# Macaron block with attention on one core: outputs' transposes at the end of step 0, twelve early maxima, the transposed score issued ahead of its tile of maxima

## The chip, the cores and the metric

The kernel runs on one core of a Trainium2 chip. The metric is the device time of one execution in microseconds (us); lower is better.

## What is computed

```python
x = x + 0.5 * ffn(layernorm(x), w_gate, w_up, w_down)      # silu(gate) * up, int8 weights / 127
qkv = einsum('bne,fe->bnf', layernorm(x), qkv_w) + qkv_b   # 16 heads of 8
scores = einsum('bhnd,bhmd->bhnm', q, k) / sqrt(8)
x = x + einsum('bne,fe->bnf', softmax(scores) @ v, out_w) + out_b
x = x + 0.5 * ffn(layernorm(x), w_gate, w_up, w_down)
```

x is 4 batches x 1024 rows x 128, all float32; the hidden width is 384.

## The kernel before

**Stages.** The first feed-forward runs over 8 blocks of 512 rows (`first_ffn`), with the projection to q, k, v of block n-2 inside block n. Then comes a short lead stage, then the attention in 32 units, then the second feed-forward. Each engine's order is written out by hand; semaphores are the only link between them.

**A unit** u is one group of 4 heads of one batch against 512 queries. It has 8 steps of 128 keys. In each step TensorE issues four pairs, k = 0 to 3. One half of a pair is `scores_b` (L936): a transposed score, keys on partitions, 512 columns, for one head of this unit; it goes to one of three PSUM banks, ps_b0, ps_b1 and ps_m, and ScalarE's exponential (L527) empties that bank. The other half is `scores_a` (L918): half a tile of plain scores of a later unit, three steps ahead. VectorE reduces each such tile (two halves, 1024 columns, bank ps_a0 or ps_a1) to its negated row maxima (L622). The two halves of a pair sit in different halves of the array's rows. After pairs 1 and 3 follows half of the product of probabilities and v of the step before (`pv`, L949); the step 0 of a unit does both halves of the last step of the unit before after its pair 1.

**Waits.** `scores_b` waits for the exponential that last read its bank; `plan_scores` chooses the banks ahead of time, the one longest unused, and `third_blocked` names the positions i = 4s + k at which ps_m may not be used, since a transpose needs it. `scores_a` waits for the reduction before the last one.

**Outputs.** ScalarE copies the finished outputs of unit u-1 out of ps_o (`copy_o`, L514) between its exponentials 1 and 2 of step 0. At the end of step `O_STEP` TensorE transposes them into ps_m (`transpose_o`, L975), and VectorE divides them and writes them out (`write_rows`, L644 and L648).

**Maxima.** In step `M_STEP` = 5, after pair 1, TensorE transposes the 16 columns of maxima of unit u+1 into ps_m (`transpose_max`, L987). VectorE makes two row sets of them (`upper_max`, L631, and `lower_max`, L635) and DMAs bring these into the stack of queries.

**Lead tiles.** The attention needs 22 tiles of maxima before its first step (`lead_max`). Ten of them are made inside blocks 5 to 7 of the first feed-forward, at the places that `EARLY_MAX` lists: (n, place), place 0 being behind the first gate and up product of block n, 1 behind the second, 2 behind the third, 3 behind the projection. The others are made in the lead stage, the last ones with a filler product ahead of each (`fill`, L863). The first lead tile waits for `qk_loaded[0]`, the eight DMAs that load the first group's stacks of q and k (L352 and L356).

Of the kernel before, what the change touches and what calls it, by code (L numbers as in the profile page):

```python
# [27 lines left out]
GH = 4  # L28
# [3 lines left out]
KT = SEQ // P  # L32
STEPS = KT
LEAD = 3
O_STEP = 2
M_STEP = 5


# [24 lines left out]
PART_BLKS = 6  # L63
FILL = 384

EARLY_MAX = {(5, 2): 0, (5, 3): 1, (6, 0): 2, (6, 1): 3, (6, 2): 4, (6, 3): 5, (7, 0): 6, (7, 1): 7, (7, 2): 8, (7, 3): 9}
LEAD_TILES = 2 * (STEPS + LEAD)


# [27 lines left out]
def third_blocked(u, s, k):  # L97


    i = GH * s + k  # L100
    if u == LAST and s >= XT_STEP - 1:
        return True
    return (u > 0 and GH * O_STEP + 2 <= i < GH * O_STEP + 6) or (u < LAST and GH * M_STEP - 1 <= i < GH * M_STEP + 3)


def plan_scores():
# [32 lines left out]
def macaron(nc, x_in, wqkv_t, qk_b, v_b, wo_t, out_b, wg_t, wu_t, wd_t, out):  # L139
    with ExitStack() as ctx:  # L140
# [414 lines left out]
        def _(dve):  # L555
# [61 lines left out]
            def maxima(v, half, s, j, bank=None):  # L617
                if s == 0 and j == 0 and past(v - 1):
                    dve.wait_ge(m_transposed, v - 1)
                a, t = s % 2, s // 2  # L620
                dve.wait_ge(a_ready, 2 * (STEPS * v + s) + j + 1)
                dve.tensor_reduce(nmax[:, half, j, a, t:t + 1], (bank or ps_a[j])[:, :, :], AX.XY, ALU.max,  # L622
                                  negate=True).then_inc(max_done, 1)
# [73 lines left out]
            second_stats(NBLK - 1)  # L697
            for i in range(len(EARLY_MAX) + 1, LEAD_TILES):
                lead_max(i)
                if i == 12:  # L700
                    split_lower(NBLK - 2)
                if i == 16:
                    split_lower(NBLK - 1)
                if i == 16:
                    upper_max(0, 0, 0)
                    lower_max(0, 0)
# [38 lines left out]
            def group(g):  # L745
                last = isinstance(g, int) and g == GROUPS - 1
                for half in range(2):
                    u = 2 * g + half
                    for s in range(STEPS):
                        ahead = s + LEAD < STEPS and not (last and half == 1) or s + LEAD >= STEPS and not last  # L750
                        v, v_half = (u + 1, 1 - half) if s + LEAD < STEPS else (u + 2, half)
                        if s == M_STEP and not (last and half == 1):
                            upper_max(u + 1, g + half, 1 - half)
                            lower_max(u + 1, 1 - half)
                        if ahead:
                            maxima(v, v_half, (s + LEAD) % STEPS, 0)
                            maxima(v, v_half, (s + LEAD) % STEPS, 1)
                        if s == O_STEP and not (isinstance(g, int) and u == 0):
                            write_rows(u - 1, g + half - 1, 1 - half)
                        if tail_step(last, half, s) is not None:  # L760
                            project(tail_step(last, half, s))
# [34 lines left out]
        def _(pe):  # L796
# [51 lines left out]
            def lead_max(i):  # L848
                s, j = i // 2, i % 2
                if i == 0:  # L850
                    pe.wait_ge(qk_loaded[0], 16 * LOADS)
                early = len(EARLY_MAX)
                if i > 0:
                    pe.wait_ge(max_done, i if i < early else i - 1)
                for kh in range(2):
                    scores_a(s // STEPS, 0, s // STEPS, s % STEPS, j, kh, ps_a[1] if i < early else ps_a[j])
# [143 lines left out]
            for n in range(NBLK):  # L1000
                first_ffn(n)
            pe.wait_ge(hid_done, CH * NBLK)
            lead_max(len(EARLY_MAX))
            pe.wait_ge(v_copied, NBLK - 2)
            down(NBLK - 1, NBLK - 1)
            lead_max(len(EARLY_MAX) + 1)
            transpose_xn(2, NBLK - 2)
            lead_max(len(EARLY_MAX) + 2)
            last_qk(NBLK - 2)
            last_v(NBLK - 2)  # L1010
            lead_max(len(EARLY_MAX) + 3)
            lead_max(len(EARLY_MAX) + 4)
            transpose_xn(2, NBLK - 1)
            pe.wait_ge(v_copied, NBLK - 1)
            fill(BLK)
            lead_max(len(EARLY_MAX) + 5)
            last_qk(NBLK - 1)
            lead_max(len(EARLY_MAX) + 6)
            transpose_max(0, 0)
            last_v(NBLK - 1)  # L1020
            lead_max(len(EARLY_MAX) + 7)
            pe.wait_ge(v_copied, NBLK)
            for i in range(len(EARLY_MAX) + 8, LEAD_TILES):
                fill(FILL)
                lead_max(i)
            pe.wait_ge(lower_done, 2 * NBLK)
# [21 lines left out]
            def group(g, c):  # L1048
                last = g == GROUPS - 1
                for half in range(2):  # L1050
                    u = 2 * g + half
                    for s in range(STEPS):
# [12 lines left out]

                        z = tail_step(last, half, s)
                        for k, (j, kh) in enumerate(((0, 0), (0, 1), (1, 0), (1, 1))):
                            rows_max(j, kh)
                            scores_b(u, c, half, s, k)
                            if k == 1:  # L1070
                                if s == M_STEP and u != LAST:
                                    transpose_max(u + 1, 1 - half)
                                pv_behind(u, g, c, s, 0)
# [71 lines left out]
```

## Time and profile before

| | us |
|---|---|
| median of three runs (874.75 to 874.88) | 874.83 |
| the profiled execution | 874.98 |
| its span in the profile | 873.2 |
| TensorE busy | 862.0 |
| VectorE busy | 746.1 |
| ScalarE busy | 631.7 |

Start and end lie 1.8 us outside the span. The page gives busy time by engine and, in its fourth part, the chain of work that ended last. TensorE's busy time here hides short waits, because the modelled ends of its matmuls run on into them; the starts of its weight loads (rows "PEld") show when it really went on. A score or a tile half is one weight load and one matmul.

### The profile page before, as it was taken

Reading aid. Unit: us, or ns where it says so; the run is one execution under the profiler, and the core shown is the slowest. Engines: PE = TensorE matmul, PEld = TensorE weight load, DVE = VectorE, ACT = ScalarE, POOL = GpSimd, SP = SyncE. Lnnn points to the kernel's source line nnn. Section 1 sums busy time; section 2 is a strip of 40 time slices with the busy share of each in tenths; the row PEclk is TensorE's granted clock in tenths of the full one; section 3 lists DMA queues with packets and bytes.
Section 4 is the critical chain, followed back from the end, with each engine's and each line's share of the span. In section 5 each row is a group of like instructions: output and inputs, shape, how many; then the busy total and the mean of one; then the engine's idle time right before and its main releaser. Section 6 shows DMA issues by size and latency. Waiting matters only on the chain.

```text
span 873.2 us, 17877 instructions
## 1 busy us (share of the span) xinstructions
PE 862.0 (99%) x7230; PEld 378.5 (43%) x7230; DVE 746.1 (85%) x977; ACT 631.7 (72%) x1157; POOL 66.6 (8%) x116
## 2 busy tenths in 40 slices
PE   8999999999999999999999999999999999999998
PEld 6665543333333333333333333333333333354665
DVE  4667799999999999999999999999999999945543
ACT  2343248888888888888888888888888888866231
POOL 4765210000000000000000000000000000001100
PEclk9999999999999999999999999999999999999999
DMA  5135332020202020202011110102020200000011
GB/s 147 66 96 179 124 121 51 3 50 2 51 2 50 2 50 3 51 5 48 17 36 26 26 38 15 44 9 50 2 50 2 51 2 2 3 3 1 25 37 36
DMA packets 17389, 34.34 MB, mean 39 GB/s; under 512 B 3212, under 2 KB 10380, under 8 KB 15260
## 3 DMA queue, kind: packets, MB, share of 16 engines
q1 hardware_dynamic: 17308, 33.21, 14.3%
q8 instruction: 57, 0.93, 0.5%
q14 instruction: 24, 0.20, 0.1%
HBM read 19.79 MB, written 12.58 MB: 37 GB/s over the span
## 4 chain that ended last, share of the span: by engine, by line
PE 90%; ACT 4%; SPq 2%; DMA 1%; POOL 1%; DVE 1%; issue 1%; POOLq 0%; DVEq 0%
PE ps_a L918 33%; PE ps_o L949 32%; PE ps_b L936 4%; PE ps_o L822 4%; PE ps_a L809 3%; PE ps_a L813 3%; PE ps_m L975 2%; ACT o_sb L514 2%; ACT probs L527 2%; PE ps_b L839 1%; PE ps_b L809 1%; PE ps_b L813 1%; DMA q_stack<-xn 1%; PE ps_m L805 1%; PE ps_a L1044 1%; PE ps_m L987 1%
## 5 line engine op out<-in xcount | busy, mean ns | idle before, releaser
L622 DVE TENSOR_REDUCE nmax<-ps_a 128x1 f32<-128x1024 f32 x512 | 605.6, 1217 | 16.5 <-PE ps_a L918 14.0
L527 ACT ACTIVATE probs<-ps_b 128x512 f32<-128x512 f32 x739 | 416.8, 597 | 87.5 <-PE ps_b L936 57.4
L918 PE MATMUL ps_a<-k_stack,q_stack 33*128 33x512 f32 x1024 | 363.7, 441 | 0.8
L949 PE MATMUL ps_o<-probs,v_all 128*9 128x256 f32 x4096 | 311.1, 381 | 0.0
L936 PE MATMUL ps_b<-q_stack,k_stack 35*128 35x512 f32 x739 | 305.2, 453 | 2.9 <-ACT probs L527 0.2
L918 PEld LDWEIGHTS ps_a<-k_stack,q_stack 33*128 33x128 f32 x1024 | 152.2, 184 | 206.2 <-DVE nmax L622 147.5
L527 ACT ACTIVATE probs<-ps_m 128x512 f32<-128x512 f32 x285 | 169.8, 596 | 18.8 <-PE ps_m L936 5.3
L936 PEld LDWEIGHTS ps_b<-q_stack,k_stack 35*128 35x128 f32 x739 | 123.4, 184 | 28.7 <-ACT probs L527 26.7
L949 PEld LDWEIGHTS ps_o<-probs,v_all 128*9 128x9 f32 x4096 | 64.0, 88 | 165.7 <-issue 89.3
L936 PE MATMUL ps_m<-q_stack,k_stack 35*128 35x512 f32 x285 | 126.5, 444 | 0.0
L415 POOL TENSOR_SCALAR ln_b<-ln_a 128x4 f32<-128x4 f32 (+1 forms) x18 | 4.2, 232 | 743.0 <-DVE ln_a L573 742.9
L473 ACT ACTIVATE silu<-ps_a 128x512 f32<-128x512 f32 x31 | 18.5, 597 | 48.6 <-PE ps_a L809 48.1
L936 PEld LDWEIGHTS ps_m<-q_stack,k_stack 35*128 35x128 f32 x285 | 52.5, 184 | 1.5 <-issue 1.3
L467 ACT COPY xT<-ps_m 128x512 f32<-128x512 f32 x24 | 14.1, 586 | 49.4 <-PE ps_m L805 49.4
L822 PEld LDWEIGHTS ps_o<-w_down,hid 128*128 128x128 f32 x360 | 42.3, 192 | 6.9 <-issue 6.5
L822 PE MATMUL ps_o<-w_down,hid 128*128 128x128 f32 x360 | 42.9, 276 | 0.0
L598 DVE TENSOR_TENSOR hid<-ps_a,silu 128x512 f32<-128x512 f32 x31 | 21.4, 690 | 24.7 <-PE ps_a L813 19.8
L809 PE MATMUL ps_a<-xT,w_gate 128*128 128x512 f32 x62 | 32.3, 602 | 1.0 <-ACT xT L467 0.8
L813 PE MATMUL ps_a<-xT,w_up 128*128 128x512 f32 x62 | 31.7, 592 | 0.0
L603 DVE SCALAR_TENSOR_TENSOR x<-ps_o,x 128x512 f32<-128x512 f32 x15 | 10.4, 692 | 23.7 <-PE ps_o L822 23.7
L424 POOL TENSOR_SCALAR xn<-x,mean,rstd 128x128 f32<-128x128 f32 x62 | 27.0, 449 | 2.4 <-DMA q_stack<-xn 0.8
L590 DVE BATCH_NORM_STATS2 stats<-x 128x6 f32<-128x128 f32 x96 | 20.9, 280 | 4.5 <-DMA x<-x_in 4.0
(74 smaller groups left out, 421.9 us busy)
## 6 DMA issues: line engine op xcount, KB each, us to landing
q_stack<-q_halves_scratch SPq DMA_DIRECT2D x64, 128.0 KB
k_stack<-k_halves_scratch SPq DMA_DIRECT2D x64, 128.0 KB
k_halves_scratch<-parts SPq DMA_DIRECT2D x9, 512.0 KB, 3.9
q_halves_scratch<-parts SPq DMA_DIRECT2D x14, 256.0 KB, 2.5
q_stack<-m_rows SPq DMA_DIRECT2D x128, 4.0 KB
out<-x SPq DMA_DIRECT2D x7, 256.0 KB, 2.3
k_halves_scratch<-parts SPq DMA_DIRECT2D x3, 256.0 KB, 3.1
k_halves_scratch<-parts SPq DMA_DIRECT2D x3, 192.0 KB, 4.7
```

The source lines that it names most:

```text
L424: ins = pool.tensor_scalar(dst[:, n % 2, j, :], x[:, t, :], mean[:, t:t + 1], rstd[:, t:t + 1], ALU.add, ALU.mult)
L473: act.activation(silu[:, c, :], bank, ACT.Silu).then_inc(silu_done, 1)
L527: act.activation(probs[:, s % 2, h, :], score_banks[scores[u, s, k][0]][:, :], ACT.Exp, scale=SCALE_QK).then_inc(exp_done, 1)
L590: ins = dve.bn_stats(stats[:, bass.ds(t, 1), :].rearrange("p o s -> p (o s)"), x[:, bass.ds(t, 1), :].rearrange("p o d -> p (o d)"))
L598: dve.tensor_tensor(hid[:, par, c, :], bank, silu[:, c, :], ALU.mult).then_inc(hid_done, 1)
L622: dve.tensor_reduce(nmax[:, half, j, a, t:t + 1], (bank or ps_a[j])[:, :, :], AX.XY, ALU.max, negate=True).then_inc(max_done, 1)
L809: pe.matmul(banks[0], w_gate[:, c * P:(c + 1) * P], xT[:, n % 2, :], start=True, stop=True).then_inc(gate_done, 1)
L813: pe.matmul(banks[1], w_up[:, c * P:(c + 1) * P], xT[:, n % 2, :], start=True, stop=True).then_inc(up_done, 1)
L822: mm = pe.matmul(ps_o[:, j * P:(j + 1) * P], hid[:, n % 2, c, j * P:(j + 1) * P], w_down[:, c, :], start=(c == 0), stop=(c == CH - 1))
L918: mm = pe.matmul((bank or ps_a[j])[:, kh, :], q_stack[rows, c, half, a, q0:q0 + P], k_stack[rows, c, a, kh * 512:(kh + 1) * 512], start=Tr ...
L936: pe.matmul(score_banks[bank][:, :], k_stack[rows, c, a, s * P:(s + 1) * P], q_stack[rows, c, half, a, :], start=True, stop=True).then_inc ...
L949: mm = pe.matmul(ps_o[VW * h:VW * h + DH + 1, cols], v_all[:, g // BG * KT + s, g % BG * GH + h, :], probs[:, s % 2, h, cols], start=(s == ...
```

## The change

- `O_STEP` goes from 2 to 0: the outputs' transposes, their block of ps_m and VectorE's `write_rows` move from step 2 to step 0.
- ps_m is blocked for five positions of a unit instead of four, at both transposes.
- `EARLY_MAX` has twelve places instead of ten: places 0 and 1 of block 5 are added. The calls of the lead stage are renumbered, which leaves one lead tile fewer ahead of block 7's projection and one filler with its tile fewer at the end.
- In each pair `scores_b` is issued ahead of `scores_a`.
- On VectorE the first reduction of step 5 comes ahead of `upper_max` and `lower_max` instead of behind them.

```diff
--- before.py
+++ after.py
@@ -32,7 +32,7 @@
 KT = SEQ // P
 STEPS = KT
 LEAD = 3
-O_STEP = 2
+O_STEP = 0
 M_STEP = 5
 
 
@@ -63,7 +63,7 @@
 PART_BLKS = 6
 FILL = 384
 
-EARLY_MAX = {(5, 2): 0, (5, 3): 1, (6, 0): 2, (6, 1): 3, (6, 2): 4, (6, 3): 5, (7, 0): 6, (7, 1): 7, (7, 2): 8, (7, 3): 9}
+EARLY_MAX = {(n, place): 4 * (n - 5) + place for n in (5, 6, 7) for place in range(4)}
 LEAD_TILES = 2 * (STEPS + LEAD)
 
 
@@ -100,7 +100,7 @@
     i = GH * s + k
     if u == LAST and s >= XT_STEP - 1:
         return True
-    return (u > 0 and GH * O_STEP + 2 <= i < GH * O_STEP + 6) or (u < LAST and GH * M_STEP - 1 <= i < GH * M_STEP + 3)
+    return (u > 0 and GH * O_STEP + 2 <= i < GH * O_STEP + 7) or (u < LAST and GH * M_STEP - 1 <= i < GH * M_STEP + 4)
 
 
 def plan_scores():
@@ -697,9 +697,9 @@
             second_stats(NBLK - 1)
             for i in range(len(EARLY_MAX) + 1, LEAD_TILES):
                 lead_max(i)
-                if i == 12:
+                if i == 14:
                     split_lower(NBLK - 2)
-                if i == 16:
+                if i == 17:
                     split_lower(NBLK - 1)
                 if i == 16:
                     upper_max(0, 0, 0)
@@ -749,11 +749,12 @@
                     for s in range(STEPS):
                         ahead = s + LEAD < STEPS and not (last and half == 1) or s + LEAD >= STEPS and not last
                         v, v_half = (u + 1, 1 - half) if s + LEAD < STEPS else (u + 2, half)
+                        if ahead:
+                            maxima(v, v_half, (s + LEAD) % STEPS, 0)
                         if s == M_STEP and not (last and half == 1):
                             upper_max(u + 1, g + half, 1 - half)
                             lower_max(u + 1, 1 - half)
                         if ahead:
-                            maxima(v, v_half, (s + LEAD) % STEPS, 0)
                             maxima(v, v_half, (s + LEAD) % STEPS, 1)
                         if s == O_STEP and not (isinstance(g, int) and u == 0):
                             write_rows(u - 1, g + half - 1, 1 - half)
@@ -1000,27 +1001,26 @@
             for n in range(NBLK):
                 first_ffn(n)
             pe.wait_ge(hid_done, CH * NBLK)
-            lead_max(len(EARLY_MAX))
+            lead_max(12)
             pe.wait_ge(v_copied, NBLK - 2)
             down(NBLK - 1, NBLK - 1)
-            lead_max(len(EARLY_MAX) + 1)
+            lead_max(13)
             transpose_xn(2, NBLK - 2)
-            lead_max(len(EARLY_MAX) + 2)
+            lead_max(14)
             last_qk(NBLK - 2)
             last_v(NBLK - 2)
-            lead_max(len(EARLY_MAX) + 3)
-            lead_max(len(EARLY_MAX) + 4)
+            lead_max(15)
+            lead_max(16)
             transpose_xn(2, NBLK - 1)
             pe.wait_ge(v_copied, NBLK - 1)
             fill(BLK)
-            lead_max(len(EARLY_MAX) + 5)
             last_qk(NBLK - 1)
-            lead_max(len(EARLY_MAX) + 6)
             transpose_max(0, 0)
+            lead_max(17)
             last_v(NBLK - 1)
-            lead_max(len(EARLY_MAX) + 7)
+            lead_max(18)
             pe.wait_ge(v_copied, NBLK)
-            for i in range(len(EARLY_MAX) + 8, LEAD_TILES):
+            for i in range(19, LEAD_TILES):
                 fill(FILL)
                 lead_max(i)
             pe.wait_ge(lower_done, 2 * NBLK)
@@ -1065,8 +1065,8 @@
 
                         z = tail_step(last, half, s)
                         for k, (j, kh) in enumerate(((0, 0), (0, 1), (1, 0), (1, 1))):
+                            scores_b(u, c, half, s, k)
                             rows_max(j, kh)
-                            scores_b(u, c, half, s, k)
                             if k == 1:
                                 if s == M_STEP and u != LAST:
                                     transpose_max(u + 1, 1 - half)
```

TensorE, a unit's step 0 from pair 2 on to step 1's product (ps_a tiles of maxima; ps_b, ps_m scores; ps_o<-probs the product). Before:

```order
L918 MATMUL ps_a1<-k_stack,q_stack 128x512 [waits max_done]
L936 MATMUL ps_b1<-q_stack,k_stack 128x512 [waits m_loaded0_0,exp_done]
L918 MATMUL ps_a1<-k_stack,q_stack 128x512
L936 MATMUL ps_m<-q_stack,k_stack 128x512 [waits exp_done]
L918 MATMUL ps_a0<-k_stack,q_stack 128x512 [waits max_done]
L936 MATMUL ps_b0<-q_stack,k_stack 128x512 [waits exp_done]
L918 MATMUL ps_a0<-k_stack,q_stack 128x512
L936 MATMUL ps_b1<-q_stack,k_stack 128x512 [waits exp_done]
L949 MATMUL ps_o<-probs,v_all 9x256 [waits o_copied,exp_done]
L949 MATMUL ps_o<-probs,v_all 9x256 x3
```

Now:

```order
L937 MATMUL ps_b0<-q_stack,k_stack 128x512 [waits m_loaded0_0,exp_done]
L919 MATMUL ps_a1<-k_stack,q_stack 128x512 [waits max_done]
L937 MATMUL ps_b1<-q_stack,k_stack 128x512 [waits exp_done]
L919 MATMUL ps_a1<-k_stack,q_stack 128x512
L976 MATMUL ps_m<-ident,o_sb 128x128 [waits m_rows_ready,exp_done,o_copied]
L976 MATMUL ps_m<-ident,o_sb 128x128 x3
L937 MATMUL ps_b0<-q_stack,k_stack 128x512 [waits exp_done]
L919 MATMUL ps_a0<-k_stack,q_stack 128x512 [waits max_done]
L937 MATMUL ps_b1<-q_stack,k_stack 128x512 [waits exp_done]
L919 MATMUL ps_a0<-k_stack,q_stack 128x512
L950 MATMUL ps_o<-probs,v_all 9x256 [waits o_copied,exp_done]
L950 MATMUL ps_o<-probs,v_all 9x256 x3
```

The transposes (L976, formerly L975) stand between step 0's pair 3 and step 1's pair 0, ps_m has left the pairs around them, and the scores stand ahead of the tiles.

TensorE, block 5 of the first feed-forward, from its first gate product to its transposes for block 6 (ps_a0, ps_b0, ps_b1 gate and up; ps_o down; ps_a1 a lead tile). Before:

```order
L809 MATMUL ps_a0<-xT,w_gate 128x512 [waits hid_done,silu_done,xT_copied]
L813 MATMUL ps_a0<-xT,w_up 128x512 [waits hid_done]
L822 MATMUL ps_o<-w_down,hid 128x128 [waits res_done,hid_done,v_copied]
L822 MATMUL ps_o<-w_down,hid 128x128 x11
L805 MATMUL ps_m<-ident,xn2 128x128 [waits xT_copied,ln2_ready]
L805 MATMUL ps_m<-ident,xn2 128x128 x3
L809 MATMUL ps_b0<-xT,w_gate 128x512 [waits lower_done]
L813 MATMUL ps_b1<-xT,w_up 128x512 [waits hid_done]
```

Now:

```order
L810 MATMUL ps_a0<-xT,w_gate 128x512 [waits hid_done,silu_done,xT_copied]
L814 MATMUL ps_a0<-xT,w_up 128x512 [waits hid_done]
L919 MATMUL ps_a1<-k_stack,q_stack 128x512 [waits qk_loaded0]
L919 MATMUL ps_a1<-k_stack,q_stack 128x512
L823 MATMUL ps_o<-w_down,hid 128x128 [waits res_done,hid_done,v_copied]
L823 MATMUL ps_o<-w_down,hid 128x128 x11
L806 MATMUL ps_m<-ident,xn2 128x128 [waits xT_copied,ln2_ready]
L806 MATMUL ps_m<-ident,xn2 128x128 x3
L810 MATMUL ps_b0<-xT,w_gate 128x512 [waits lower_done]
L814 MATMUL ps_b1<-xT,w_up 128x512 [waits hid_done]
```

A lead tile stands ahead of the down product and another behind the second up product; the wait for qk_loaded0 has come forward to the first.

VectorE, a unit's steps 4 and 5. Before:

```order
L622 TENSOR_REDUCE nmax<-ps_a1 128x1 [waits a_ready]
L631 CAST m_rows<-ps_m 16x128 [waits m_loaded0_1,m_loaded0_0,m_transposed]
L635 TENSOR_TENSOR m_rows<-ps_m,m_rows 16x128 [waits m_upper_done]
L622 TENSOR_REDUCE nmax<-ps_a0 128x1 [waits a_ready,m_transposed]
L622 TENSOR_REDUCE nmax<-ps_a1 128x1 [waits a_ready]
```

Now:

```order
L622 TENSOR_REDUCE nmax<-ps_a1 128x1 [waits a_ready]
L622 TENSOR_REDUCE nmax<-ps_a0 128x1 [waits a_ready,m_transposed]
L631 CAST m_rows<-ps_m 16x128 [waits m_loaded0_1,m_loaded0_0,m_transposed]
L635 TENSOR_TENSOR m_rows<-ps_m,m_rows 16x128 [waits m_upper_done]
L622 TENSOR_REDUCE nmax<-ps_a1 128x1 [waits a_ready]
```

One reduction has passed ahead of the two row sets.

## Rows read from the trace of the kernel before

**Rows 1.** The page: clock line of part 2 and engine line of part 4.
```profile
PEclk9999999999999999999999999999999999999999
...
PE 90%; ACT 4%; SPq 2%; DMA 1%; POOL 1%; DVE 1%; issue 1%; POOLq 0%; DVEq 0%
```

**Rows 2.** Chain that ended last in order of time: start, us, what; one unit apart.
```profile
269.85 1.03 PE ps_o L949 x16
290.71 1.03 PE ps_o L949 x16
```

**Rows 3.** Timeline, steps 0 and 1 of unit 7: start, us, engine, line, out<-in [idle<-releaser].
```profile
270.76 0.18 PEld L918 LDWEIGHTS ps_a<-k_stack,q_stack 33*128 33x128 f32 x1 [0.43 <-issue]
...
270.90 0.59 ACT L514 COPY o_sb<-ps_o 128x512 f32<-128x512 f32 x1 [0.15 <-PE ps_o L949]
...
271.38 0.60 ACT L527 ACTIVATE probs<-ps_b 128x512 f32<-128x512 f32 x1
...
271.87 0.60 ACT L527 ACTIVATE probs<-ps_m 128x512 f32<-128x512 f32 x1
272.03 0.18 PEld L936 LDWEIGHTS ps_b<-q_stack,k_stack 35*128 35x128 f32 x1 [0.51 <-ACT probs L527]
...
272.52 0.12 PEld L949 LDWEIGHTS ps_o<-probs,v_all 128*9 128x9 f32 x8 [0.31 <-ACT probs L527]
...
273.07 0.18 PEld L918 LDWEIGHTS ps_a<-k_stack,q_stack 33*128 33x128 f32 x1 [0.43 <-DVE nmax L622]
...
273.74 0.12 PEld L949 LDWEIGHTS ps_o<-probs,v_all 128*9 128x9 f32 x8 [0.36 <-issue]
```

**Rows 4.** Timeline, end of step 2 and start of step 3, weight loads.
```profile
276.71 0.42 PEld L975 LDWEIGHTS ps_m<-ident,o_sb 128*128 128x128 f32 x4 [0.43 <-issue]
...
277.30 0.18 PEld L918 LDWEIGHTS ps_a<-k_stack,q_stack 33*128 33x128 f32 x1 [0.17 <-issue]
```

**Rows 5.** Timeline, steps 5 and 6 of the same unit.
```profile
282.61 0.18 PEld L936 LDWEIGHTS ps_b<-q_stack,k_stack 35*128 35x128 f32 x1 [0.17 <-ACT probs L527]
...
283.04 0.09 PEld L987 LDWEIGHTS ps_m<-ident,nmax 128*16 128x16 f32 x1 [0.24 <-DVE nmax L622]
...
283.67 0.28 DVE L635 TENSOR_TENSOR m_rows<-ps_m,m_rows 16x128 fp32r<-16x128 f32 x1
283.79 0.18 PEld L918 LDWEIGHTS ps_a<-k_stack,q_stack 33*128 33x128 f32 x1 [0.43 <-issue]
...
283.88 8.09 DVE L622 TENSOR_REDUCE nmax<-ps_a 128x1 f32<-128x1024 f32 x7
...
284.49 0.12 PEld L949 LDWEIGHTS ps_o<-probs,v_all 128*9 128x9 f32 x8 [0.25 <-issue]
...
285.13 0.18 PEld L918 LDWEIGHTS ps_a<-k_stack,q_stack 33*128 33x128 f32 x1 [0.52 <-DVE nmax L622]
```

**Rows 6.** Timeline of TensorE's matmuls, feed-forward blocks 5 and 6.
```profile
61.98 2.84 PE L822 MATMUL ps_o<-w_down,hid 128*128 128x128 f32 x24
...
67.25 1.02 PE L809 MATMUL ps_a<-xT,w_gate 128*128 128x512 f32 x2
...
75.82 2.94 PE L822 MATMUL ps_o<-w_down,hid 128*128 128x128 f32 x24
...
82.01 1.02 PE L809 MATMUL ps_a<-xT,w_gate 128*128 128x512 f32 x2
```

**Rows 7.** Timeline of SyncE's issues, then the DMA view of 64 to 65 us.
```profile
58.75 0.64 SPq L356 DMA_DIRECT2D k_stack<-k_halves_scratch  x1
...
DMA packets 131, 0.22 MB, mean 217 GB/s; under 512 B 25, under 2 KB 25, under 8 KB 131
```

**Rows 8.** Chain that ended last: a filler product before one of the last lead tiles.
```profile
120.80 0.84 PE ps_o L863 x2
```

**Rows 9.** Timeline, the last unit's step 0.
```profile
773.01 0.58 ACT L514 COPY o_sb<-ps_o 128x512 f32<-128x512 f32 x1
...
773.31 1.16 PE L1044 MATMUL ps_a<-w_out,wi 128*128 128x128 f32 x8
```

## Prediction, made before the changed kernel was run

> **What bounds the kernel now.** I read the page's chain first: 90% of it is TensorE, at a granted clock of full speed (2.4 GHz) in every slice [rows 1]. So a change counts only where it moves TensorE's next instruction. The chain in order of time then shows a regular beat: the sixteen-matmul product at a unit's start recurs every 290.71 - 269.85 = 20.86 us [rows 2], and does so through the middle of the run. What is won or lost in one unit is therefore multiplied by about thirty. To see what a unit is made of I took the timeline of one unit and looked at the starts of the weight loads, because the page's busy time covers TensorE's short waits.
>
> An undisturbed half step is two pairs, 0.67 us (load at 273.07, product's load at 273.74), and half a product, 0.55 us (272.52 to 273.07) [rows 3]: 1.21 us. VectorE needs 1.16 us a tile when it runs back to back (8.09 us for 7) [rows 5], so it keeps up with TensorE, with only 4% in hand. ScalarE is faster than either except where it copies the outputs.
>
> Two places break the beat. First, step 0 to step 1: ScalarE begins the copy at 270.90, so the exponentials of step 0's pairs 2 and 3 start at 271.38 and 271.87. TensorE, three banks ahead, has to wait for the first of them: the score of step 1's pair 1 loads at 272.03, that is 0.05 us behind that exponential's end, and the product behind it waits for the second, 271.87 + 0.60 + 0.05 = 272.52 [rows 3]. Second, step 5: with ps_m blocked the score of pair 1 waits until 282.61, VectorE sits idle until the maxima are transposed, takes its next tile only at 283.88, and TensorE then waits for it at 285.13 [rows 5].
>
> **The outputs' transposes.** They cost 277.30 - 276.71 = 0.59 us of TensorE's time in step 2, in which nothing else of it runs [rows 4]. Moved to the end of step 0 they meet the wait just named. I follow the new order. The copy ends at 270.90 + 0.59 = 271.49, so the transposes load at 271.54. Step 1's pair 0 follows 0.59 us later, 272.13. With ps_m blocked, pair 1 waits for the exponential of step 0's pair 3: 271.87 + 0.60 + 0.05 = 272.52, and that is where the product loads now. A product loads 0.43 us behind the load of a pair that had to wait; I take this from the maxima's transpose, which does so behind such a score, 283.04 - 282.61 [rows 5]. So the product comes at 272.95, 0.43 later than now. Step 2 gives back 0.59. Net -0.16 us a unit. VectorE's two instructions for the outputs fit: by an estimate from the same pace it holds a tile to about 272.7, then writes the rows in some 0.6, and the score that needs them is the fourth of step 1, at 272.95 + 0.55 + 0.1 = 273.6. The bounds: if the transposes were hidden whole, -0.59; if the first wait moved behind them whole (the copy late by another exponential, 0.49 from 271.38 to 271.87 [rows 3]), +0.33. I take -0.16, since each link in it is a measured start. Thirty units, 1 to 30: -4.8 us. The fifth blocked position costs nothing at the normal beat beyond the wait counted here.
>
> The blocked pair's cover is thin: it holds because ScalarE takes the copy directly when the product ends. If TensorE became faster there, the copy would still set 271.54.
>
> **Step 5.** The score of pair 1 still waits to 282.61, for the same exponential; now the tile's half waits behind it, so the tile is whole only about 0.54 us later, near 283.15 (0.43 as above, and 0.1 for the signal). VectorE takes it at once, ahead of the row sets. Those start at 283.15 + 1.16 = 284.31; the second one begins about 0.3 later, 0.28 long, and is done at 284.88; TensorE sees it 0.11 later (today it ends at 283.67 + 0.28 = 283.95, and the score waiting for it loaded 0.43 ahead of the product at 284.49, at 284.06 [rows 5]), at 284.99. The scores that need ps_m again begin step 6. Without either wait step 6 would start at 283.79 + 0.66 + 0.55 = 285.00 instead of 285.13 [rows 5]. So -0.12 us a unit, with a margin of 0.01: if the row sets come later, up to the 0.12 is lost again, and more if the tile is whole only 0.66 us behind its load as in a pair that follows another (0). Thirty units, 0 to 29: -3.6 us. The maxima's DMAs start 0.9 us later and have some 5 us to the next unit.
>
> **Scores ahead of tiles.** At the normal beat both halves load within the same hundredths and share the array in time; who is first changes nothing, and in today's pairs the two halves of the array already take turns at being first, pairs 0 and 1 against 2 and 3, at the same 1.21 us. Nothing for it beyond step 5.
>
> **Twelve early tiles.** The first one is issued where block 5's down product now starts, at 61.98 [rows 6], and it waits for the stacks. The last of their eight DMAs is issued only at 58.75 + 0.64 = 59.39 [rows 7], with 128 KB in pieces of 8 KB; the DMA view shows no piece of that size begun behind 64 us (131 packets, all 131 under 8 KB) [rows 7], so the data land in 64 to 65.4; the latest bound allows an engine's queue to drain behind them. I take 65.4, as the DMA engines are crowded to 67 us. Today the first tile is asked for only behind the block's third gate and up products, which begin at 67.25 [rows 6], so this wait does not exist. TensorE now stands 3.4 us, with the down product queued behind. Cost of the tiles themselves: 0.66 for the first, and for their surroundings the difference between block 6, which has them, and block 5: (82.01 - 75.82) - (67.25 - 61.98) = 0.92 [rows 6]. Together 5.0 us. Given back in the lead stage: one tile ahead of the projection, 0.66, and a filler with its tile, 0.84 + 0.66 [rows 8]: 2.2. VectorE has two tiles less to reduce there as well, so it does not become the bound. Net +2.8, with +1.5 and +3.0 as its ends.
>
> **Last unit.** There a projection stands directly behind step 0's pairs, at 773.31, and the copy ends at 773.01 + 0.58 = 773.59 [rows 9]. TensorE now waits 0.34 for it and spends 0.59: 0.93 later, a tenth more for the two banks, and about 0.5 back in step 2. +0.5 us.
>
> **Sum.** -4.8 - 3.6 + 2.8 + 0.5 = -5.1 us: span 873.2 to 868.1, profiled execution 874.98 to 869.9. The runs' median stands 0.15 below that execution, so 869.8.
>
> **Clock.** Rows 1 show full clock in every slice, and nowhere in the trace does TensorE stand as long as 3.4 us between matmuls. The Trainium skill, in "TensorE: Matmul & The Clock Gate", section on the HAM clock gate, says that an engine left idle falls to half clock and earns the full one back by work. No stretch here tests it; it speaks against the early tiles, and by it the sum would be some 3 us worse.
>
> **Rivals.**
> (a) The clock falls in the new stand of block 5. Price: the matmuls behind it at 1.2 GHz; a down product takes 2.84 us (at 61.98 [rows 6]), so half speed through it and a little more costs about 3 us. Result 872.8. For: the stand is longer than any now. Against: it is one stand amid dense work. 15%.
> (b) Step 5 gives nothing and step 0 half: the row sets are late by a few hundredths and the pair behind the transposes waits longer. -2.4 + 3.3 = +0.9, result 875.7; that is within 0.2%. 12%.
> (c) The change of issue order upsets the sharing of the array: a tile's half that finds its rows taken by the last score runs alone, 0.21 us (half of the 0.43 above). It decides from two such pairs a unit: 31 x 2 x 0.21 = +13 against -5.1, result 877.7, slower. For: behind a wait the two now start together in a new order. Against: today exactly those pairs run one after the other, and the equal beat of both row orders. 7%.
> (d) The transposes hide better, -0.3 in place of -0.16: result 865.6. 8%.
> My forecast has 58%, with its own range 868.3 to 871.8.
>
> **Range and chances.** A measurement can tell 0.2%, 1.75 us. Faster by more than that (under 873.1) are the forecast, (d) and most of (a): 0.78. Within it: (b) and the rest of (a): 0.14. Slower: (c) and a little: 0.08. The range 866.0 to 874.5 leaves out (b), (c) and the ends.
>
> **What would show it.** Right if the beat of the sixteen-matmul product is 20.58 us; if L976's load comes 0.05 us behind the copy's end and the product of step 1 0.43 behind its pair; if step 6 begins 1.21 us after step 5's third pair with no wait for L622; if the first L919 load of block 5 stands at 65.4 and the attention's first score comes 2.8 us later than now. Wrong if the early wait is under 2 or over 5 us, if the clock row shows less than full anywhere behind 62 us, or if the beat stays at or above 20.8.

## The result, and the profile after

| | before | after |
|---|---|---|
| median of nine runs, us | 874.87 | 877.36 |
| ratio, with its 95% interval | | 1.0032 (1.0023 to 1.0040) |
| the profiled execution, us | 874.98 | 879.25 |
| its span, us | 873.2 | 877.5 |

The change makes the kernel slower by 0.32%. The forecast was 869.8, with a range to 874.5: wrong in sign, and outside its range. The profiled execution is the slowest of the nine; it had the mean granted clock 0.996, the other eight 0.998. That difference is part of the finding.

The page of the kernel after (engine busy time, the clock row, the chain by engine):

```profile
PE 860.1 (98%) x7228; PEld 370.7 (42%) x7228; DVE 751.1 (86%) x977; ACT 634.9 (72%) x1157; POOL 66.6 (8%) x116
...
PEclk9998999999999999999999999999999999999999
...
PE 87%; DVE 5%; SPq 2%; DMA 2%; POOL 1%; ACT 1%; issue 1%; POOLq 0%; DVEq 0%
```

Two things answer to [rows 1]. The clock row has an 8 where it had nothing but 9. And the chain now has VectorE with 5%, from 1%. The busy time of TensorE is 1.9 us less than before, in a span 4.3 longer: TensorE waits more.

The beat, from the chain in order of time (start, us, what), three units apart; it answers to [rows 2]:

```profile
254.84 0.98 PE ps_o L950 x16
...
317.22 0.98 PE ps_o L950 x16
```

62.38 / 3 = 20.79 us a unit. Over the 29 units from 1 to 29 the starts of the first scores give 20.786, and 20.862 before. The forecast had 20.58.

The end of step 0 and step 1, unit 7 (it answers to [rows 3] and [rows 4]):

```profile
276.69 0.58 ACT L514 COPY o_sb<-ps_o 128x512 f32<-128x512 f32 x1 [0.16 <-PE ps_o L950]
...
277.17 1.09 ACT L527 ACTIVATE probs<-ps_b 128x512 f32<-128x512 f32 x2
277.32 0.42 PEld L976 LDWEIGHTS ps_m<-ident,o_sb 128*128 128x128 f32 x4 [0.48 <-ACT o_sb L514]
...
277.91 0.18 PEld L937 LDWEIGHTS ps_b<-q_stack,k_stack 35*128 35x128 f32 x1 [0.17 <-ACT probs L527]
...
278.31 0.18 PEld L937 LDWEIGHTS ps_b<-q_stack,k_stack 35*128 35x128 f32 x1 [0.22 <-ACT probs L527]
...
278.74 0.12 PEld L950 LDWEIGHTS ps_o<-probs,v_all 128*9 128x9 f32 x8 [0.24 <-issue]
...
279.29 0.18 PEld L937 LDWEIGHTS ps_b<-q_stack,k_stack 35*128 35x128 f32 x1 [0.43 <-ACT probs L527]
```

Counted from the third pair of step 0 (276.55 here, 270.76 before), the copy, the transposes (+0.77), the two pairs (+1.36, +1.76), the product (+2.19) and the next pair (+2.74) all stand where the working put them: it had +0.78, +1.37, +1.76, +2.19, +2.74.

Steps 4 to 6 of the same unit (it answers to [rows 5]):

```profile
286.56 0.18 PEld L937 LDWEIGHTS ps_b<-q_stack,k_stack 35*128 35x128 f32 x1 [0.43 <-ACT probs L527]
...
287.02 0.18 PEld L937 LDWEIGHTS ps_b<-q_stack,k_stack 35*128 35x128 f32 x1 [0.27 <-ACT probs L527]
...
287.02 0.18 PEld L919 LDWEIGHTS ps_a<-k_stack,q_stack 33*128 33x128 f32 x1
...
287.59 2.51 DVE L622 TENSOR_REDUCE nmax<-ps_a 128x1 f32<-128x1024 f32 x2 [0.21 <-PE ps_a L919]
...
288.23 0.18 PEld L937 LDWEIGHTS ps_b<-q_stack,k_stack 35*128 35x128 f32 x1
...
288.86 0.09 PEld L988 LDWEIGHTS ps_m<-ident,nmax 128*16 128x16 f32 x1 [0.45 <-DVE nmax L622]
...
290.84 0.18 PEld L937 LDWEIGHTS ps_m<-q_stack,k_stack 35*128 35x128 f32 x1 [0.43 <-ACT probs L527]
```

Step 4's third and fourth pair before, for comparison (the rest stands in [rows 5]):

```profile
280.94 0.18 PEld L936 LDWEIGHTS ps_b<-q_stack,k_stack 35*128 35x128 f32 x1
...
281.04 0.19 PEld L936 LDWEIGHTS ps_b<-q_stack,k_stack 35*128 35x128 f32 x1
```

Now step 4's third pair loads at 286.56. Its fourth should follow some 0.1 us later, as it did before, at 286.67. But its score waits for ScalarE until 287.02, and the tile's half, now behind it, goes with it. So VectorE, idle for 0.21 us, starts on that tile only at 287.59, and the maxima's transpose at 288.86 has VectorE as its releaser: it had to stand 0.63 us behind the pair at 288.23, where before 0.43 was enough (283.04 - 282.61). From step 4's third pair to step 6's first it takes 4.28 us; before, 280.94 to 285.13, 4.19.

The first feed-forward's block 5, TensorE's matmuls (it answers to [rows 6]):

```profile
61.15 1.02 PE L814 MATMUL ps_a<-xT,w_up 128*128 128x512 f32 x2
65.86 1.22 PE L919 MATMUL ps_a<-k_stack,q_stack 33*128 33x512 f32 x2 [3.70 <-DMA k_stack<-k_halves_scratch]
67.01 5.49 PE L823 MATMUL ps_o<-w_down,hid 128*128 128x128 f32 x24
72.29 0.76 PE L806 MATMUL ps_m<-ident,xn 128*128 128x128 f32 x4
...
75.86 1.02 PE L810 MATMUL ps_a<-xT,w_gate 128*128 128x512 f32 x2
```

And the stretches 62 to 66 and 66 to 73 us in the view by windows (length, busy us of PE, PEld, DVE, ACT and POOL with their counts, then granted clock, DMA share, GB/s):

```profile
62.00:66.00 4.00, 0.30 (x2) 0.14 (x1) 1.16 (x2) 0.00 (x0) 2.42 (x5) 0.97 0.77 209
66.00:73.00 7.00, 7.00 (x31) 6.35 (x32) 1.69 (x2) 0.00 (x0) 0.00 (x0) 0.53 0.31 116
```

TensorE stands (runs no matmul) from 62.2 to 65.86, held by the stacks' DMA, and 66 to 73 us pass at a mean granted clock of 0.53: nearly all of it at 1.2 GHz. The down product takes 5.49 us, against 2.84 in [rows 6]. The first score of the attention comes at 129.7 instead of 123.7.

The whole difference of the two spans, 4.3 us, read from the starts of the units: +6.0 up to the first score, +0.3 in unit 0 (the run with the new order alone, below, has the same +0.3 there, since the first score now stands ahead of its tile's half), -2.2 in units 1 to 29 (29 x 0.076), -0.2 in unit 30, +0.4 from the last unit to the end.

### The profile page after: what moved, and what is told of

Its sections match the earlier page's. It is cut to its first block, busy times and chain, and to the rows that moved or that the text cites. A ratio compares the mean times of both kernels' runs of the same rounds, so it can differ in the third digit from the quotient of the medians.

```text
span 877.5 us, 17873 instructions
## 1 busy us (share of the span) xinstructions
PE 860.1 (98%) x7228; PEld 370.7 (42%) x7228; DVE 751.1 (86%) x977; ACT 634.9 (72%) x1157; POOL 66.6 (8%) x116
## 4 chain that ended last, share of the span: by engine, by line
PE 87%; DVE 5%; SPq 2%; DMA 2%; POOL 1%; ACT 1%; issue 1%; POOLq 0%; DVEq 0%
PE ps_o L950 29%; PE ps_b L937 27%; PE ps_m L937 9%; DVE nmax L622 4%; PE ps_o L823 4%; PE ps_a L810 2%; PE ps_m L976 2%; PE ps_a L814 2%; PE ps_a L919 2%; PE ps_b L810 1%; PE ps_b L814 1%; DMA q_stack<-xn 1%; PE ps_b L840 1%; PE ps_m L988 1%; PE ps_m L806 1%; PE ps_a L1044 1%
## 5 line engine op out<-in xcount | busy, mean ns | idle before, releaser
L622 DVE TENSOR_REDUCE nmax<-ps_a 128x1 f32<-128x1024 f32 x512 | 616.1, 1221 | 25.4 <-PE ps_a L919 23.4
L527 ACT ACTIVATE probs<-ps_b 128x512 f32<-128x512 f32 x769 | 430.7, 595 | 81.5 <-PE ps_b L937 50.3
L919 PE MATMUL ps_a<-k_stack,q_stack 33*128 33x512 f32 x1024 | 384.3, 451 | 3.7 <-DMA k_stack<-k_halves_scratch 3.7
L937 PE MATMUL ps_b<-q_stack,k_stack 35*128 35x512 f32 x769 | 312.0, 455 | 0.6 <-ACT probs L527 0.2
L937 PEld LDWEIGHTS ps_b<-q_stack,k_stack 35*128 35x128 f32 x769 | 128.7, 184 | 174.3 <-ACT probs L527 164.7
L527 ACT ACTIVATE probs<-ps_m 128x512 f32<-128x512 f32 x255 | 151.6, 595 | 17.6 <-PE ps_b L937 1.8
L919 PEld LDWEIGHTS ps_a<-k_stack,q_stack 33*128 33x128 f32 x1024 | 156.8, 184 | 13.8 <-issue 5.6
L937 PE MATMUL ps_m<-q_stack,k_stack 35*128 35x512 f32 x255 | 113.6, 446 | 0.0
L937 PEld LDWEIGHTS ps_m<-q_stack,k_stack 35*128 35x128 f32 x255 | 47.0, 184 | 54.4 <-ACT probs L527 52.7
L823 PE MATMUL ps_o<-w_down,hid 128*128 128x128 f32 x360 | 45.6, 286 | 0.0
```

What stands on the lines that cost most here:

```text
L527: act.activation(probs[:, s % 2, h, :], score_banks[scores[u, s, k][0]][:, :], ACT.Exp, scale=SCALE_QK).then_inc(exp_done, 1)
L823: mm = pe.matmul(ps_o[:, j * P:(j + 1) * P], hid[:, n % 2, c, j * P:(j + 1) * P], w_down[:, c, :], start=(c == 0), stop=(c == CH - 1))
L919: mm = pe.matmul((bank or ps_a[j])[:, kh, :], q_stack[rows, c, half, a, q0:q0 + P], k_stack[rows, c, a, kh * 512:(kh + 1) * 512], start=Tr ...
L937: pe.matmul(score_banks[bank][:, :], k_stack[rows, c, a, s * P:(s + 1) * P], q_stack[rows, c, half, a, :], start=True, stop=True).then_inc ...
```

## The experiments

Read off the two traces, the loss has two sources, which the runs are to separate: the two early tiles, with their stand and the low clock behind it, and the units, where the order within a pair lets the tile's half wait behind a score that a barred bank holds up. The rivals are that the low clock had nothing to do with the stand but with the DMAs of those microseconds, that the order alone upsets the array, and that VectorE's new order is what costs. The beat given with each run is the mean of units 1 to 29 in its profile.

**The early tiles taken back.** The changed kernel, but:

```diff
-EARLY_MAX = {(n, place): 4 * (n - 5) + place for n in (5, 6, 7) for place in range(4)}
+EARLY_MAX = {(5, 2): 0, (5, 3): 1, (6, 0): 2, (6, 1): 3, (6, 2): 4, (6, 3): 5, (7, 0): 6, (7, 1): 7, (7, 2): 8, (7, 3): 9}
```

with the lead stage's calls of before, on both engines.

> The changed kernel with the ten early places and the lead stage of before; everything in the units as changed. Theory A (the loss sits in the lead stage: the first early tile stands until the stacks have landed, and the clock falls in that stand; the units gain 0.08 us each): first score back at 123.7, beat of a unit 20.79, time 874.9 - 2.4 + 0.7 = 873.2. Rival B (the loss sits in the units or the last unit, through the issue order): time stays near 877, beat above 20.86 somewhere.

Measured: 872.87 us (ratio to before 0.9976, 0.9967 to 0.9986), beat 20.786, first score 123.2, clock full. What the other parts bring stays, a gain of 2 us, and the 4.5 us between this and the changed kernel belong to the two early tiles.

**The early tiles alone.** The reverse: the kernel before with the twelve places and their lead stage.

```diff
-EARLY_MAX = {(5, 2): 0, (5, 3): 1, (6, 0): 2, ...}
+EARLY_MAX = {(n, place): 4 * (n - 5) + place for n in (5, 6, 7) for place in range(4)}
```

> The kernel before with the twelve early places and their lead stage, nothing else. Theory A: first score of the attention 4 to 6 us late, beat 20.86, granted clock at half for some us from about 67 us, time 878.5 to 881. Rival A2 (the clock fell by chance or for another reason, only the wait counts): clock full throughout, 3.9 + 1.6 - 2.2 = +3.3, time 878.1. Rival B: within 1 us of before, 874 to 876.

Measured: 880.18 us (1.0063, 1.0046 to 1.0080), beat 20.854, first score 128.1. The same stand is there and the same fall of the clock, here shorter (mean clock 0.998 over the span of the profiled execution, as in most runs of the changed kernel). TensorE behind the stand:

```profile
65.52 0.73 PE L918 MATMUL ps_a<-k_stack,q_stack 33*128 33x512 f32 x2 [3.25 <-DMA k_stack<-k_halves_scratch]
66.17 4.57 PE L822 MATMUL ps_o<-w_down,hid 128*128 128x128 f32 x24
```

The down product takes 4.57 us. The estimate for the wait alone, at a full clock, was 878.1; all four executions lie above it, at 879.12 to 881.32.

**The stand filled.** Four products of no use (`FILL_STAND = 4`) stand ahead of the first early tile and write a bank that the tile then overwrites:

```diff
+                if (n, place) == (5, 0):
+                    for _ in range(FILL_STAND):
+                        pe.matmul(ps_a[1][:, 0, :], ident[:, :], xT[:, 0, :], start=True, stop=True)
                 if (n, place) in EARLY_MAX:
                     lead_max(EARLY_MAX[n, place])
```

> The changed kernel with four filler products (identity by xT into the unused bank ps_a1, 3.4 us) ahead of the first early tile; they only fill the stand. Theory A: clock full throughout, the down product behind the stand takes 2.9 us and not 5.5, first score at 127 to 128, time 877.4 less 1.5 to 2.5: 875.4. Rival E (the fall has another cause, the DMA load of these microseconds): clock falls all the same, time 877.4 or more.

Measured: 876.12 us (1.0017, 1.0007 to 1.0026), beat 20.787, first score 126.5. TensorE's matmuls, then two windows:

```profile
62.02 3.60 PE L863 MATMUL ps_a<-xT,ident 128*128 128x512 f32 x8
65.83 0.73 PE L923 MATMUL ps_a<-k_stack,q_stack 33*128 33x512 f32 x2 [0.21 <-DMA k_stack<-k_halves_scratch]
66.49 2.94 PE L824 MATMUL ps_o<-w_down,hid 128*128 128x128 f32 x24
...
72.67 1.02 PE L811 MATMUL ps_a<-xT,w_gate 128*128 128x512 f32 x2
```

```profile
62.00:66.00 4.00, 3.79 (x10) 1.50 (x9) 1.17 (x2) 0.00 (x0) 2.43 (x5) 1.00 0.79 221
66.00:70.00 4.00, 4.00 (x31) 3.54 (x32) 1.75 (x2) 0.09 (x1) 0.00 (x0) 1.00 0.40 151
```

The tile comes at the same 65.83, held by the same DMA, but the clock is full and the down product back at 2.94 us. From the first tile to the block's third gate product it takes 72.67 - 65.83 = 6.84 us, in the changed kernel 75.86 - 65.86 = 10.00: the fall cost 3.2 us in that profiled execution. Between the medians it is 1.2 us (877.36 - 876.12): eight of the changed kernel's nine executions had the mean clock 0.998 and not 0.996, so less time at the low clock. The DMA load from 62 to 66 us is nearly the same here (share 0.79 against 0.77), so the rival that blamed the DMAs falls. The filler does not keep the clock up every time: one of the ten executions still had the mean clock 0.998, and took 878.32 us.

Without the fall the first score is 2.8 us late (126.5 against 123.7). That flatters the early tiles, since the first score now stands ahead of its tile's half. The filler product behind the first two pairs has the same place in both orders; first the kernel before, then this run:

```profile
124.38 0.30 PEld L863 LDWEIGHTS ps_o<-xT,ident 128*128 128x128 f32 x2 [0.37 <-issue]
```

```profile
127.39 0.30 PEld L868 LDWEIGHTS ps_o<-xT,ident 128*128 128x128 f32 x2 [0.37 <-issue]
```

It is 3.0 us late. Between the medians of this run and of the one with ten places it is 876.12 - 872.87 = 3.25.

**The tile's half first again.** The changed kernel, but:

```diff
-                            scores_b(u, c, half, s, k)
                             rows_max(j, kh)
+                            scores_b(u, c, half, s, k)
```

> The changed kernel with the tile's half issued ahead of the score again, the rest as changed. Theory C (in step 4 the last score waits for its bank, since ps_m is barred one position earlier than the banks' turn allows; with scores first the tile's half waits behind it, VectorE gets the last tile of maxima late and their transpose waits for it): the transpose of the maxima no longer waits for VectorE, comes 0.2 us earlier, beat 20.59, time 877.4 - 6 = 871.4. Rival D (the order within a pair makes no difference and the blocked positions alone cost the gain): beat 20.79, time 877.4.

Measured: 873.10 us (0.9977, 0.9967 to 0.9987), beat 20.615. The time is 1.7 above what was expected. The beat is 0.025 longer than worked out, and the low clock lasted longer here: four of the ten executions, the profiled one among them, had the mean clock 0.996 (873.4 to 874.3 us), the other six 0.998 (871.8 to 873.2 us). That the order of issue costs in the changed kernel holds. Steps 4 and 5, the score that waits and the maxima's transpose:

```profile
286.10 0.18 PEld L937 LDWEIGHTS ps_b<-q_stack,k_stack 35*128 35x128 f32 x1 [0.17 <-ACT probs L527]
...
287.74 0.09 PEld L988 LDWEIGHTS ps_m<-ident,nmax 128*16 128x16 f32 x1 [0.25 <-DVE nmax L622]
```

The score of step 4 waits here too. But the tile's half has gone ahead, and the transpose comes 1.64 us behind that score; in the changed kernel, 288.86 - 287.02 = 1.84, 0.20 more. The beats differ by 20.786 - 20.615 = 0.17: the order of issue costs 0.17 us a unit, some 5 us in all, and this place accounts for all of it.

**Both taken back.** Ten early places and the tile's half first: the changed kernel, with

```diff
-EARLY_MAX = {(n, place): 4 * (n - 5) + place for n in (5, 6, 7) for place in range(4)}
+EARLY_MAX = {(5, 2): 0, (5, 3): 1, (6, 0): 2, ...}
...
-                            scores_b(u, c, half, s, k)
                             rows_max(j, kh)
+                            scores_b(u, c, half, s, k)
```

and the lead stage's calls of before.

> Both repairs at once: the changed kernel with ten early places and the tile's half issued first. If the two faults are independent: first score 123.2, beat 20.615, time 872.87 - 30 x 0.17 = 867.8. If they share a cause the gains do not add and it stays near 870 or above.

Measured: 867.70 us (0.9922, 0.9905 to 0.9938), beat 20.618. 872.87 - 867.70 = 5.2, and 30 x 0.17 = 5.1: the two faults are independent, and with both out of the way what is left of the change is worth 0.8%.

**Scores first alone.** The kernel before, with the two lines of the pair exchanged.

```diff
-                            rows_max(j, kh)
                             scores_b(u, c, half, s, k)
+                            rows_max(j, kh)
```

> The kernel before with the scores issued ahead of the tile's halves, nothing else. Theory C: here the held halves are not the ones VectorE waits for last (in step 5 it is at the row sets, in step 1 it is still reducing), so nothing changes: beat 20.86, time 874.9. Rival D2 (holding a tile's half costs wherever a score waits): beat 20.95 or more, time above 877.

Measured: 874.70 us (1.0001, 0.9992 to 1.0011), beat 20.854. The order by itself costs nothing in the kernel before. The reason given in the expectation, that no held half there is one for which VectorE is out of work, fits its trace: the reduction behind the row sets starts 283.69 - 280.75 = 2.94 us behind step 4's third pair, before 283.88 - 280.94 = 2.94. This also disposes of the prediction's rival (c), the array's sharing. The time that (c) named, 877.7, lies close to the measured 877.36, but by chance.

**The barred position.** Ten early places, scores first, and the bar at the maxima begun one position later (20 to 23 in place of 19 to 23):

```diff
-(u < LAST and GH * M_STEP - 1 <= i < GH * M_STEP + 4)
+(u < LAST and GH * M_STEP <= i < GH * M_STEP + 4)
```

> Ten early places, scores first as changed, but ps_m is barred from position 20 on instead of 19, so that step 4's last score may use it. Theory C: no score of step 4 or of step 5's first half step waits for its bank any more, the last tile of maxima reaches VectorE 0.35 us earlier, beat 20.53, time 872.87 - 30 x 0.26 = 865.1. Rival F (the maxima's transpose then waits for the exponential that reads ps_m, or VectorE's time is the bound): beat 20.7 or more, time above 870.

Measured: 866.40 us (0.9905, 0.9889 to 0.9922), beat 20.556. It is the largest single repair in the units: 872.87 - 866.40 = 6.5 us.

**The same with the tile's half first.** On top of the last edit:

```diff
-                            scores_b(u, c, half, s, k)
                             rows_max(j, kh)
+                            scores_b(u, c, half, s, k)
```

> The run with ten early places and ps_m barred from position 20 on, with the tile's half first. Theory C: where no score of step 4 waits, the order within a pair has nothing to hold back, so this equals the one with scores first: beat 20.53 to 20.56, time 866 to 866.5. Rival G (the order is worth something by itself): beat further down, by 0.1 or more, time under 864.

Measured: 865.00 us (0.9887, 0.9870 to 0.9903), beat 20.521: the best version, 9.8 us under the kernel before (874.81 beside it). Chain, three units apart, and steps 4 to 5 around the maxima's transpose:

```profile
247.27 0.98 PE ps_o L950 x16
...
308.84 0.98 PE ps_o L950 x16
```

```profile
279.93 0.18 PEld L937 LDWEIGHTS ps_b<-q_stack,k_stack 35*128 35x128 f32 x1
...
280.04 0.19 PEld L937 LDWEIGHTS ps_b<-q_stack,k_stack 35*128 35x128 f32 x1
...
280.76 0.09 PEld L988 LDWEIGHTS ps_m<-ident,nmax 128*16 128x16 f32 x1 [0.54 <-DVE nmax L622]
```

61.57 / 3 = 20.52. No score waits in these steps, the pairs at 279.93 and 280.04 follow each other at once, and the transpose has VectorE's reduction as releaser and nothing else. It is 1.4 us better than with the scores first, where it had been expected equal, at 866 to 866.5 us and a beat of 20.53 to 20.56: a miss, though the rival's 864 was not reached either. The traces show where most of it lies. Step 4's third pair and the maxima's transpose with the scores first, then the third pair with the tile's half first, whose transpose, at 280.76, stands above:

```profile
279.45 0.18 PEld L937 LDWEIGHTS ps_b<-q_stack,k_stack 35*128 35x128 f32 x1 [0.43 <-ACT probs L527]
...
281.53 0.09 PEld L988 LDWEIGHTS ps_m<-ident,nmax 128*16 128x16 f32 x1 [0.57 <-DVE nmax L622]
```

```profile
278.72 0.18 PEld L937 LDWEIGHTS ps_b<-q_stack,k_stack 35*128 35x128 f32 x1
```

It is 2.08 us from the one to the other with the scores first, 2.04 with the tile's half first. The beats differ by 20.556 - 20.521 = 0.035, over 30 units 1.05 of the 1.4 us. So here, where the transpose waits for VectorE alone, the order has a small price of its own; why it is 0.04 is not shown.

**VectorE's order taken back.** As the run with ps_m barred from 20 on and scores first, but the two row sets ahead of step 5's first reduction.

```diff
-                        if ahead:
-                            maxima(v, v_half, (s + LEAD) % STEPS, 0)
                         if s == M_STEP and not (last and half == 1):
                             upper_max(u + 1, g + half, 1 - half)
                             lower_max(u + 1, 1 - half)
                         if ahead:
+                            maxima(v, v_half, (s + LEAD) % STEPS, 0)
                             maxima(v, v_half, (s + LEAD) % STEPS, 1)
```

> Ten early places, scores first, ps_m barred from 20 on, but VectorE's two row sets ahead of the first reduction of step 5, as before the change. The prediction's step on that order (VectorE sits idle until the maxima are transposed and TensorE waits for it in step 6): beat 20.556 + 0.1 = 20.65, time 869.5. Rival: since the transpose now comes earlier the order is worth nothing, 866.4.

Measured: 869.54 us (0.9941, 0.9925 to 0.9958), beat 20.675. With the bar at 20, VectorE's new order is worth 0.12 us a unit (20.675 - 20.556), 3.1 us in all.

**The outputs' transposes alone.** The kernel before, with:

```diff
-O_STEP = 2
+O_STEP = 0
```

> The kernel before with the outputs' transposes at the end of step 0, nothing else (four blocked positions, tile's half first, VectorE's order and the lead stage of before). The step of the prediction on these transposes: beat 20.86 - 0.16 = 20.70, time 874.9 - 4.8 + 0.5 = 870.6. Rival: the move gains nothing by itself, 874.9.

Measured: 870.22 us (0.9951, 0.9934 to 0.9967), beat 20.695. It is -0.167 a unit, where the prediction had -0.16.

**Eleven early places.** As the run with ps_m barred from 20 on, scores first, and place 1 of block 5 as the first early one, with the lead stage's calls counted on from eleven:

```diff
+EARLY_MAX = {(5, 1): 0, (5, 2): 1, (5, 3): 2, (6, 0): 3, (6, 1): 4, (6, 2): 5, (6, 3): 6, (7, 0): 7, (7, 1): 8, (7, 2): 9, (7, 3): 10}
...
-                    pe.wait_ge(max_done, i if i < early else i - 1)
+                    pe.wait_ge(max_done, i if i <= early else i - 1)
```

> Eleven early places, place 1 of block 5 being the first, scores first, ps_m barred from position 20 on. Theory A: at place 1 (about 66 us) the stacks have just landed, so TensorE stands under 0.5 us, the clock stays full, and one filler with its tile (1.5) goes for 0.8 in the block: time 866.4 - 0.7 = 865.7, beat 20.556. If the stand is there as well: 867 or more.

Measured: 867.82 us (0.9925, 0.9908 to 0.9941), beat 20.557; 1.4 us more than with ten, where 0.7 less was expected. The first early tile and, at the end of block 7, the eleventh and twelfth tiles:

```profile
66.85 0.73 PE L919 MATMUL ps_a<-k_stack,q_stack 33*128 33x512 f32 x2
```

```profile
102.33 0.73 PE L919 MATMUL ps_a<-k_stack,q_stack 33*128 33x512 f32 x2
104.47 0.70 PE L919 MATMUL ps_a<-k_stack,q_stack 33*128 33x512 f32 x2 [1.41 <-DVE nmax L622]
```

The stand is gone, as expected: the tile goes at 66.85 with no wait. What I had missed is the bank. Early tiles all go to ps_a1, later ones to ps_a0 or ps_a1 by turns; with an odd number of early ones the twelfth goes to ps_a1 behind the eleventh, and waits 1.41 us for VectorE. That is most of the 2.1 us between expected and measured; the rest is open. One of the four executions had the mean clock 0.998 and took 869.36 us, though the profiled one, at a full clock, shows no stand longer than this 1.41 us.

## Why the prediction was wrong

**The outputs' transposes: right.** -0.16 a unit was forecast, -0.167 measured alone, and every start of the chain came within 0.01 us.

**Step 5: the step that failed.** The prediction said of the fifth barred position that it "costs nothing at the normal beat beyond the wait counted here", and of step 5 that the score of pair 1 "still waits to 282.61, for the same exponential", with the tile's half behind it the only new thing; it had -0.12 a unit. It had followed the wait in the trace of before without following the banks' turn. In the changed kernel ps_m comes round at position 16, so its next turn would be position 19, step 4's last score, which is the first barred one. Before, ps_m came round at 17, and position 19 needed no ps_m. Now that score must take the bank used two positions earlier, and waits 0.35 us; with scores first the last half tile of maxima waits behind it, VectorE gets it 0.35 us late, and the maxima's transpose waits for VectorE. That wait is the whole error. Counted from step 4's third pair, step 5's pair 1 was put at 282.61 - 280.94 = 1.67 and loads at 288.23 - 286.56 = 1.67; the transpose was put at 283.04 - 280.94 = 2.10 and loads at 288.86 - 286.56 = 2.30. Measured: +0.09 in these steps instead of -0.12.

What moved the turn is the fifth barred position at the outputs. With position 6 barred, `plan_scores` gives ps_m the positions 7, 10, 13, 16; with 6 open it would give 6, 9, 12, 15, 18, and position 19 would have its bank from three positions back, as in the run with the outputs' transposes alone, which has 6 open and no wait at 19. This is worked through from the plan in the kernel; no run takes back the fifth position alone.

The error of 0.2 us a unit is 6.1 us of the 7.6 by which the forecast was off (30 x (0.28 - 0.076)). The runs with and without the bar at 19 show its price, which is more than the error, as the pairs around it come earlier too: it costs 6.5 us with scores first (872.87 to 866.40) and 2.7 with tiles first (867.70 to 865.00). VectorE's new order itself gave 0.12 a unit, measured with the bar at 20.

**Scores ahead of tiles.** "Nothing for it beyond step 5" holds in the kernel before (874.70) and is wrong in the changed one, by 5.2 us, for the reason just told. Scores wait in both kernels; the order costs only where what stands behind the waiting score is what another engine is out of work for.

**Twelve early tiles.** +2.8 was forecast. The run with the filled stand has its first score 2.8 us late, but the match is partly luck: at the filler behind it, where the order within a pair does not count, it is 3.0, and 3.25 between the medians with and without the two tiles. The stand is 3.85 us (65.86 against the 62.0 at which TensorE was ready), not 3.4, so the tiles and their surroundings cost 3.85 + 0.66 + 0.92 = 5.4. What the later blocks and the lead stage give back is the remainder, 5.4 - 3.0 = 2.4, not 2.2.

**The clock: rival (a), given 15%, came true.** It was priced at 3 us. It cost 3.2 in the profiled execution, and 1.2 between the medians with and without the filler. The rows of before [rows 1] could not show it, as nothing before stood so long; the rule of the Trainium skill, "TensorE: Matmul & The Clock Gate", section on the HAM clock gate, that an idle engine falls to half clock and has to earn the full one back, holds here, with 0.53 as mean granted clock from 66 to 73 us. A stand that was itself forecast at 3.4 us deserved more than 15%.

**Last unit.** +0.5 was forecast; +0.4 from the last unit's first score to the end.

Together: 869.8, 6.1 for step 5 and the order, and about 1.2 for the clock make 877.1; measured 877.36. The 0.2 to 0.4 us more for the early tiles and the 0.1 less for the last unit lie within what is left.

## What to carry to other kernels

When a change bars a shared buffer for longer or at another time, write out anew who holds which buffer at each position: a wait seen in the trace of before belongs to a rotation that the change may shift, and the next victim is one place earlier. Issue first what the engine behind is out of work for, and remember that an order which is free today can cost once its first member waits at another place. A load that is asked for earlier is a wait plus what the idle engine loses: ask when the data land before you move the first consumer, and fill or avoid a stand of TensorE that is longer than any in the trace. In the traces here the low clock followed waits of 3.25 to 3.70 us that nothing filled, and did not follow the one of 1.41 us (eleven early places).

## What was not expected of the hardware

The same program with the same stand had the low clock for a different time in different executions: mean clock 0.996 in one of nine and 0.998 in the others, 879.25 us against 876.93 to 877.85. With the tile's half first it was 0.996 in four of ten. Four products that compute nothing, 3.60 us in the stand, took the median from 877.36 to 876.12 without moving the tile behind them, and kept the clock full in nine of ten executions.
